# The last band's rows reach the first expert by one-hot products, and the second expert's rows are turned inside the first one's second product

**Profiler page.** How to read it: one execution, slowest core, us unless ns; L and a number is a source line. 1 busy time by engine, 2 the same in 40 slices (tenths; PEclk the granted TensorE clock), 3 DMA queues, 4 the chain that set the end, 5 groups by cost and what they waited for, 6 DMA issues and landing times.

```text
span 603.7 us, 11790 instructions
## 1 busy us (share of the span) xinstructions
PE 523.9 (87%) x4472; PEld 295.9 (49%) x4472; DVE 405.7 (67%) x697; ACT 339.8 (56%) x665; POOL 217.8 (36%) x404
## 2 busy tenths in 40 slices
PE   6579999999999999999999999999996409999920
PEld 4234444444444454544445455565664207888720
DVE  2697777787888767798865869986777722222227
ACT  4247676676767776765676766667782102322404
POOL 5735453111225215004621510462014740545540
PEclk9798999999999999999999999999998557999985
DMA  7622352322322323222222342111000021543124
GB/s 161 170 92 75 77 138 66 99 87 89 109 81 71 99 76 102 61 82 74 58 61 68 85 101 59 33 44 40 3 19 27 32 57 26 147 126 97 55 92 133
DMA packets 49190, 47.88 MB, mean 79 GB/s; under 512 B 13251, under 2 KB 38709, under 8 KB 49136
## 3 DMA queue, kind: packets, MB, share of 16 engines
q1 hardware_dynamic: 40800, 31.93, 19.3%
q0 software_dynamic: 5488, 12.73, 7.0%
q10 hardware_dynamic: 2848, 2.49, 1.3%
HBM read 31.67 MB, written 16.06 MB: 79 GB/s over the span
## 4 chain that ended last, share of the span: by engine, by line
PE 70%; DVE 16%; DMA 7%; issue 2%; ACT 2%; POOL 1%; ACTq 0%; SPq 0%; POOLq 0%; DVEq 0%
PE ps L947 32%; PE ps L1009 16%; DVE row_max L1450 8%; PE ps L1170 6%; PE ps L1182 5%; PE ps L949 4%; PE ps L1049 1%; DVE heads L1521 1%; DMA k_stacks<-k_dram 1%; DMA max_dram<-max_turned 1%; DMA k_dram<-k_late 1%; DVE x_tok L1750 1%; PE ps L1159 1%; DMA w_nat<-in_qkv_w 1%; POOL xd L834 1%
## 5 line engine op out<-in xcount | busy, mean ns | idle before, releaser
L1450 DVE TENSOR_REDUCE row_max<-ps 128x1 f32<-128x1024 f32 x256 | 297.2, 1211 | 88.8 <-PE ps L947 45.8
L1287 ACT ACTIVATE probs<-ps 128x512 f32<-128x512 f32 x512 | 268.3, 606 | 88.6 <-PE ps L949 46.8
L947 PE MATMUL ps<-k_stacks,q_stacks 96*128 96x512 bf16 x448 | 145.3, 390 | 11.9 <-DVE row_max L1450 5.4
L947 PE MATMUL ps<-q_stacks,k_stacks 99*128 99x512 bf16 (+1 forms) x512 | 142.4, 355 | 0.9 <-ACT probs L1287 0.5
L1009 PE MATMUL ps<-probs,v_unit 128*32 128x256 f32 x2048 | 124.0, 382 | 0.0
L949 PE MATMUL ps<-distance,slope_eye 128*128 128x128 bf16 x512 | 110.7, 222 | 0.0
L1009 PEld LDWEIGHTS ps<-probs,v_unit 128*32 128x32 f32 x2048 | 59.9, 109 | 51.4 <-issue 9.4
L947 PEld LDWEIGHTS ps<-k_stacks,q_stacks 96*128 96x128 bf16 x448 | 39.5, 99 | 81.5 <-DVE row_max L1450 29.3
L947 PEld LDWEIGHTS ps<-q_stacks,k_stacks 99*128 99x128 bf16 x512 | 48.7, 98 | 41.6 <-ACT probs L1287 12.4
L949 PEld LDWEIGHTS ps<-distance,slope_eye 128*128 128x128 bf16 x512 | 50.6, 99 | 25.8 <-issue 2.2
L1371 ACT ACTIVATE probs<-ps 128x640 f32<-128x640 f32 x32 | 22.5, 703 | 64.4 <-PE ps L1170 64.4
(11 more groups left out here) (256 smaller groups left out, 443.7 us busy)
## 6 DMA issues: line engine op xcount, KB each, us to landing
k_stacks<-k_dram SPq DMA_DIRECT2D x46, 144.0 KB
q_stacks<-q_dram SPq DMA_DIRECT2D x46, 72.0 KB
w<-in_w SPq DMA_DIRECT2D x12, 256.0 KB, 2.9
xd<-blank POOLq DMA_DIRECT2D x8, 325.0 KB, 2.9
probs<-xd SPq DMA_DIRECT2D x8, 325.0 KB, 4.0
k_stacks<-in_c_alibi_k SPq DMA_DIRECT2D x24, 96.0 KB
out_dram<-out_t SPq DMA_DIRECT2D x16, 128.0 KB
yt<-zeros POOLq DMA_DIRECT2D x4, 512.0 KB, 3.0
```

The costliest lines, as they stand in the source:

```text
L947: mm = pe.matmul(out, lhs, rhs, start=True, stop=at is None)
L1287: act.activation(probs[:, k % KEPT, HALF * e:HALF * (e + 1)], ps[:, ring_of(n), :], ACT.Exp).then_inc(ring_read, 1)
L1450: dve.tensor_reduce(row_max[:, m % 2, i:i + 1], max_pair(k).rearrange("p a n -> p (a n)"), AX.X, ALU.max).then_inc(mx_used, 1)
```

**Old kernel.**

- time, median of 3 runs: 607.17 us (606.3 to 608.48)
- the profiled execution: 605.97 us
- its span in the profile: 603.7 us
- TensorE busy: 523.9 us, 87% of the span
- VectorE busy: 405.7 us, 67%
- ScalarE busy: 339.8 us, 56%
- GpSimd busy: 217.8 us, 36%
- chain that ended last: TensorE 70%, VectorE 16%, DMA 7%, issue 2%

**Reference program.**

```python
probs = softmax(x @ router_weight)
top_p, top_i = top_k(probs, 2);  top_p = top_p / sum(top_p)
order = argsort(top_i.reshape(-1));  sorted_exp = flat_exp[order]
within = arange(N * TOP_K) - offsets[sorted_exp]
keep = within < cap
slot = where(keep, sorted_exp * cap + within, N_EXP * cap)
padded_tokens = zeros((N_EXP * cap + 1, H)).at[slot].set(x[tok_id])[:-1]
exp_in = padded_tokens.reshape(N_EXP, cap, H)
act = gelu(einsum('ech,ehf->ecf', exp_in, moe_w1))
exp_out = einsum('ecf,efh->ech', act, moe_w2).reshape(N_EXP * cap, H)
moe = zeros((N, H)).at[padded_ids].add(exp_out * padded_probs[:, None])
return hidden_after_attn + moe
```

**Change tried.** The rows of expert 0 are loaded once bands 0 to 3 are scattered. What the last band has for expert 0 is added in PSUM: VectorE makes, for each of its two tiles, a table of 128 x 640 ones and zeros (`chosen`, the token's slot compared with the slot numbers), and TensorE multiplies the tile's rows by it; the loaded rows are turned by products with the identity that add to the same PSUM. `xd` is blanked at the start, so slots that were not filled yet are zeros. GpSimd starts the last band's scatters once that load has landed. The target rows and weights of expert 0 (`columns[0]`) come by a DMA of their own, behind the load of expert 1. The rows of expert 1 are turned ahead of the last quarter of expert 0's second product. TensorE also gets 8 products ahead of the last band's ranking and 6 behind it whose results nothing reads (`unread`), and it waits for the last attention output to be copied before the `TAIL`.

```diff
@@ buffers
+        spare = v_unit[:].rearrange("p k n e d -> p (k n e d)")
+        slot_numbers = spare[:, 0:CAP]
+        chosen = spare[:, CAP:(1 + PER_S) * CAP].rearrange("p (a n) -> p a n", a=PER_S)
+        place = sb("place", [P, PER_S])
@@ SyncE
+            sp.dma_start(slot_numbers, t["c_slots"].partition_broadcast(P)).then_inc(numbers_loaded, 16)
+            sp.wait_ge(scattered, 16 * TOP * SPANS[LAST][0])
+            load_x(0, 0)
             sp.wait_ge(scattered, 16 * TOP * NT)
-            load_x(0, 0)
             load_x(1, 1)
+            with nc.allow_non_contiguous_dma(reason="two values per row"):
+                sp.dma_start(columns[0][:], xd[0:CAP, TO:XW].rearrange("(a p) w -> p a w", p=P)).then_inc(first_columns, 16)
@@ GpSimd, late()
                     if stage == SCATTER0:
+                        if c == LAST:
+                            pool.wait_ge(x_loaded[0], 16)
@@ TensorE
+            def unread(count):
+                for i in range(count):
+                    pe.matmul(ps[:, 7, :], ones[:], slope_eye[:, 0:4, :].rearrange("p h n -> p (h n)"),
+                              start=True, stop=True)
+
+            pe.wait_ge(o_kept, PAIRS)
             for stage, c in TAIL[len(TAIL_FIRST):]:
+                if (stage, c) == (RANK, LAST):
+                    unread(8)
                 late(stage, c)
+            unread(6)
+
+            def turn_first():
+                for j, a in enumerate(tiles(LAST)):
+                    pe.wait_ge(place_ready, j + 1)
+                    for bank, lo, hi in ((0, 0, 512), (1, 512, CAP)):
+                        pe.matmul(ps[:, bank, 0:hi - lo], row_of[0][:, a, 0:D], chosen[:, j, lo:hi],
+                                  start=(j == 0), stop=False)
+                pe.wait_ge(x_loaded[0], 16)
+                for a in range(CT):
+                    mm = pe.matmul(ps[:, a // 4, (a % 4) * P:(a % 4 + 1) * P], x_in[0][:, a, 0:D], ident[:],
+                                   start=False, stop=(a in (3, CT - 1)))
+                mm.then_inc(e_turned, 1)
@@ TensorE, down()
                 for f in range(FT):
+                    if isinstance(e, int) and e == 0 and f == FT - 1:
+                        turn_x(1, 1)
                     pe.wait_ge(h_kept, e * FT + (f + 1))
...
-            pe.wait_ge(slots_ready, BANDS)
-            turn_x(0, 0)
+            turn_first()
             up(0, 0)
@@ TensorE, body()
-                if has(e, 1):
+                if has(e, 1) and not (isinstance(e, int) and e == 0):
                     turn_x(e + 1, 1 - u)
@@ VectorE, stage SLOT, after fits
+                    if c == LAST:
+                        dve.wait_ge(numbers_loaded, 16)
+                        done(dve.tensor_tensor(place[:], hot_any[:, chunk(c), 0],
+                                               fits[:, 0:we].rearrange("p (a e) -> p a e", e=EXPERTS)[:, :, 0], ALU.mult))
+                        for j in range(w):
+                            dve.tensor_scalar(chosen[:, j, :], slot_numbers, place[:, j:j + 1], None,
+                                              ALU.is_equal).then_inc(place_ready, 1)
@@ VectorE, keep_x()
-                dve.tensor_copy(columns[u][:], x_in[u][:, :, TO:XW])
+                if not (isinstance(e, int) and e == 0):
+                    dve.tensor_copy(columns[u][:], x_in[u][:, :, TO:XW])
@@ VectorE, keep_y()
                 dve.wait_ge(e_kept, e + 1)
+                if isinstance(e, int) and e == 0:
+                    dve.wait_ge(first_columns, 16)
@@ constants
+        "c_slots": (np.arange(CAP) - EXPERTS * CAP).astype(np.float32),
```

More of the change, by code:

```diff
@@ L357, in body @@
         scattered = sem("scattered")
+        numbers_loaded, place_ready, first_columns = sem("numbers_loaded"), sem("place_ready"), sem("first_columns")
         w_loaded = [sem(f"w_loaded{u}") for u in range(2)]
```

**Effect.** New time over old: 0.984, so faster.

The changed kernel takes 598.64 us (median of 4 runs, 598.2 to 600.86), against 606.75 us for the kernel before beside it (4 runs, 606.3 to 608.48). The ratio is 0.984, with a 95% interval of 0.981 to 0.987: faster, by 8.1 us between the medians. The forecast was 597.7 us. The profiled execution, the longest of the four, took 600.86 us with a span of 598.4.

What follows compares the result with a forecast made beforehand. The prediction took a serial chain on nearly idle engines between attention and the experts to bound the kernel. Its terms, -8 -2 +0.5 = about -9.5 us, led to 597.7 us, 8 times in 10 between 595.5 and 601.5.

Steps and rivals of the forecast that it cites:

- The earlier start: Between attention and the experts: the first expert's first product starts near 492 instead of 500.04, 8 us earlier.
- The clock's gain: At the first expert's first product: the unread products lift TensorE's clock from half, giving most of another 2.2 us.
- The stall of 0.5 us: Inside the first expert's second product: the second expert's rows land near 499.2, so a stall of 0.5 us is likely.
- The way to the other side: Before the experts: half-clock unread products and the slow two-value load cancel all gains; about 608 us; slower given 0.03.
- The sum of -9.5 us: Over the whole kernel: -8 for the start, -2 for the clock, +0.5 for the stall, about -9.5 us.

**Why the prediction was right, and what it mis-sized.**

The main cause: the first expert no longer waits for the last band's scatters and the load behind them. With only this undone (no tables, the load behind all scatters again, all else of the change kept) the kernel took 608.68 us, 0.9998 of the kernel before in the same job. With the whole change it took 598.64 us, 0.984 of the kernel before beside it.

- **The earlier start, forecast as 8 us, was 7.6.** This is the time from the copy of the last attention output to the first expert's first product, 41.20 us before and 33.58 after. The forecast let the load start behind the fourth band's last scatter, by the durations of the old trace, and that held: the rows were there before the table products ended. The two tables of ones and zeros took 0.55 us each on VectorE, less than the 0.9 allowed, and the tokens' slots ahead of them 0.38. The three groups of products (one for each table, one with the identity) were sized at 1.1 us each, a quarter of the 4.31 us that a first product takes for four times their columns; they came to 2.40 us for the two tables and 1.13 for the identity, 3.5 us instead of 3.3.
- **The clock's gain, forecast as about 2 us, was 2.0, but the reason given was too simple, and the size in part luck.** The first expert's first product fell from 6.56 to 4.57 us. The forecast gave this to the products that nothing reads. Without them that product still took 4.58 us, because the clock rose while the table products ran; only the table products were slower, 3.80 us instead of 2.40, and the first product started 1.5 us later. With them but without the early rows TensorE idled, the clock was back at half (0.51) in the wait, and the first product took 6.63 us. So the early rows alone bring the first product to full clock, the unread products add 1.5 us by the trace where real work follows them, and without the early rows they did not shorten the first product.
- **The stall of 0.5 us inside the second product did not come.** The forecast turned the second expert's rows ahead of the last quarter of the first expert's second product and expected TensorE to wait for them there. By its own times that was an allowance and no sum: rows at 499.2 us, and three quarters of the product through at about 499.7 (a first product of 4.31 us from 492, and three quarters of 4.47). The rows were there in time. The place of that turn is what avoided it: with the turn ahead of the product, as before the change, TensorE waited 2.54 us, the clock fell to half in the wait, and the second expert's first product started 4.3 us later. A smaller loss stood in its place: the second expert's first product took 4.57 us where it took 4.31 before, and the gain fell from 9.6 us at its start to 9.3 at the end of the last expert's first product.
- **A loss of 2 us at the end was missing from the sum.** The forecast assumed that whatever the first expert gains moves the end unchanged. In the trace 9.3 us were gained at the end of the last expert's first product and 7.3 at the last scatter, because VectorE began its last two pieces of weighing after waits of 2.5 us each, where it waited 0.54 us before. A DMA of 896 pairs of values in the otherwise unchanged kernel brought the same waits, moved the last scatter from 9.5 to 11.49 us behind the last first product, and made that kernel 1.0037 times as long (1.001 to 1.0064). The change adds such a DMA, the target rows and weights of the first expert, and a load of slot numbers. That this DMA causes the loss in the changed kernel is therefore likely but not shown, as no run left it out there, and how packets that landed long before hold up these pieces is open. Writing out VectorE's loop or moving its instructions by 32 places left the waits. The profiler's recording may have a part in it: the traces with the waits hold 49,990 DMA packets or more against 49,190, and 7,807 to 7,885 semaphore events against 8,575, and no run separates the two.
- **The way to the other side did not show.** The forecast's strongest rival had the unread products stay at half clock and hold up the last ranking, and the two-value load of the first expert's target rows and weights hold up the second expert, with all gains gone. The eight unread products ahead of the ranking did run at half clock, 3.57 us in all, but ended just as the ranking's input came, and the ranking followed it by 0.06 us as before; and the two-value load, 5 KB in 3.3 us, was in time. The Trainium skill, in DMA: Bandwidth & Descriptors, section Rules for kernel authors, counts transfers under 64 KB as mostly overhead; the trace agrees, since 325 KB took 3.1 us on the same queue.

The sum of -9.5 us thus met -9.3 at the end of the last first product, and the end kept 7.5 of it in the trace and 8.1 between the medians. That the measured 598.64 us came within 1 us of the forecast 597.7, with a loss of 2 us in no term, is in part luck: the kernel before took 606.75 us beside the changed one, where the forecast started from 607.17, and the medians show 0.6 us more gain than the trace.

**What to carry to other kernels.**

Where a load waits for a chain of scatters, look for the part of its rows that are final earlier: load these, and add the few that are late by a product with a table of ones and zeros, which here took 3.5 us from the fits to the end of the table products, where scatters and load took 10.9 us from the fits to the landed rows. Products that nothing reads, put in only for TensorE's clock, brought 1.5 us by the trace where real work followed them at once, which the times do not resolve; where TensorE stood idle behind them the first product was as slow as before (6.63 us against 6.56). A two-values-per-row load may cost something though its own landing is off the path, so look at the end of the trace as well: such a load in the otherwise unchanged kernel came with 1.0037 of its time, part of which the recording may make.

**What the runs showed of the hardware that was not expected.**

- Behind a wait of 2.54 us on TensorE the granted clock was 0.50 in the next window of 2 us, and the work that followed took another 1.7 us (transposes 1.33 us instead of 0.55, second product 5.42 instead of 4.47).
- 896 transfers of two values each, issued at 463 us, came with waits of 2.5 us on VectorE at 578 and 581 us, and with 2.0 us more in front of the last scatter. The same showed in the changed kernel and in its variants, with 10.5 to 11.6 us from the end of the last first product to the last scatter against 9.5. Whether it also happens without the recording is open.
